# A Mamba-2 kernel on one core: the next block's tokens, B, C and time steps are prepared inside the running block's slots

## The edit

The split tokens get two buffers (`h_hi`, `h_lo` by block parity) and the transposes go through the bank `misc` in place of `pj`. The preparation of the next block is spread: the tokens are transposed at the end of slot 5 and in slot 6 and split in slot 6, the time steps are projected at the end of slot 6, and B and C are projected and convolved in slot 7. B and C are one tile of 128 rows; a DMA copies C to the lower half. The time steps are projected with the tokens as the stationary operand (24 matmuls with 32 columns), so that they need no transpose. The loads, norms and modulations of the next tokens move one or two slots earlier. The products of decays are four scans per block that start at 1. `transpose_b` moves behind the slot's last tile and `take_b` into slot 1. The diff is cut to the matmul and VectorE sides, ScalarE's preparation and the DMA of C.

```diff
-        h_hi = sb("h_hi", [P, KH, T], F32R)
-        h_lo = sb("h_lo", [P, KH, T], F32R)
-
+        h_hi = sb("h_hi", [P, IPB, KH, T], F32R)
+        h_lo = sb("h_lo", [P, IPB, KH, T], F32R)
         cc = sb("cc", [P, 2, T])
-        bb = sb("bb", [NS, T])
+        bc = sb("bc", [P, T])
+        bb = bc[0:NS, :]
...
                 if exists(b, j, 0):
                     if at.st == 0:
-                        wait_apart(sp, s["dat_taken"], 4 * at.i + 4)
+                        sp.wait_ge(s["bc_ready"], 2 * at.i + 2)
+                        sp.dma_start(cc[0:NS, at.q, :], cc[NS:P, at.q, :]).then_inc(s["c_moved"], 16)
+                        wait_apart(sp, s["dat_taken"], 6 * at.i + 6)
                         sp.dma_start(a_dram[at.q], tl[0:HEADS, 0, :]).then_inc(s["decay_stored"], 16)
                         sp.dma_start(p_dram[at.q], tl[0:HEADS, 1, :]).then_inc(s["decay_stored"], 16)
                         wait_apart(sp, s["decay_stored"], 32 * at.i + 32)
...
-                        act.activation(tl[64:96, 0, :], pj[n][64:96, :], ACT.Copy).then_inc(s["dt_copied"], 1)
-                    act.activation(dst, pj[n][0:rows, :], ACT.Identity,
-                                   bias=cb[0:rows, ch:ch + 1], scale=cw[0:rows, ch, TAPS - 1:TAPS]
-                                   ).then_inc(s["bc_init"], 1)
+            def start_bc(i):
+                act.wait_ge(s["bcp_ready"], i + 1)
+                act.activation(bc[:, :], misc[:, :], ACT.Identity,
+                               bias=cb[:, YT:YT + 1], scale=cw[:, YT, TAPS - 1:TAPS]).then_inc(s["bc_init"], 1)
+
+            def finish_bc(i, q):
+                act.wait_ge(s["bc_step"], 4 * i + 4)
+                act.activation(cc[NS:P, q, :], bc[NS:P, :], ACT.Silu).then_inc(s["bc_ready"], 1)
+                act.activation(bb, bb, ACT.Silu).then_inc(s["bc_ready"], 1)
+
+            def decay_exp(i):
+                act.wait_ge(s["dtc"], 8 * i + 8)
+                act.activation(a_t[:, :, :], a_t[:, :, :], ACT.Exp).then_inc(s["da_exp"], 1)
 
             def softplus_parts(i):
                 act.wait_ge(s["a_done"], i + 1)
...
@@ -454,24 +472,17 @@
                 nxt = exists(b, j, at.st - SPI)
                 m, u = At(b, j - 1), At(b, j - 3)
 
+                if nxt and at.st == 7:
+                    softplus_parts(at.i + 1)
                 if out:
                     for t in range(TPS):
...
-                if new and at.st == 0:
-                    act.wait_ge(s["dtc"], 8 * at.i + 8)
-                    act.activation(a_t[:, :, :], a_t[:, :, :], ACT.Exp).then_inc(s["da_exp"], 1)
-                if new and at.st == 0:
-                    for n, dst in ((0, bb[:, :]), (1, cc[:, at.q, :])):
-                        act.wait_ge(s["bc_step"], 8 * at.i + 7 + n)
-                        act.activation(dst, dst, ACT.Silu).then_inc(s["bc_ready"], 1)
-
...
+                        act.wait_ge(s["decay_stored"], 32 * at.i + 32)
                     act.wait_ge(s["o_ready"], SPI * at.i)
                     act.wait_ge(s["ry_done"], at.i)
...
+                    decay_exp(at.i + 1)
+                    finish_bc(at.i + 1, (at.q + 1) % IPB)
 
             run(act, slot)
 
...
+                    halos(YT, 1, s["halo_bc"], 6 * batch)
+                dve.wait_ge(s["bc_init"], i + 1)
+                if q == 0:
+                    dve.tensor_copy(tail[:, YT, :], misc[:, T - TAPS + 1:T]).then_inc(s["bc_step"], 1)
+                else:
+                    dve.wait_ge(s["halo_bc"], 6 * batch + 6)
+                    dve.tensor_tensor(bc[:, 0:TAPS - 1], bc[:, 0:TAPS - 1], halo[:, YT, :], ALU.add).then_inc(s["bc_step"], 1)
+                for k in range(TAPS - 1):
+                    off = TAPS - 1 - k
+                    dve.wait_ge(s["bc_step"], 4 * i + k + 1)
+                    dve.scalar_tensor_tensor(bc[:, off:T], misc[:, 0:T - off], cw[:, YT, k:k + 1], bc[:, off:T],
+                                             ALU.mult, ALU.add).then_inc(s["bc_step"], 1)
+                if q == 0:
+                    dve.sem_inc(s["halo_bc"], 1)
+
+            def split_tokens(i, q, kk):
+                dve.wait_ge(s["ht_ready"], 2 * i + kk + 1)
+                dve.tensor_copy(h_hi[:, q, kk, :], misc[:, :]).then_inc(s["hh_done"], 1)
+                dve.wait_ge(s["hh_done"], 2 * i + kk + 1)
+                dve.tensor_tensor(h_lo[:, q, kk, :], misc[:, :], h_hi[:, q, kk, :].bitcast(F32), ALU.subtract
+                                  ).then_inc(s["hl_done"], 1)
...
             def decays(i):
                 dve.wait_ge(s["dat_ready"], i + 1)
                 wait(dve, s["decay_stored"], 32 * i)
-                dve.tensor_copy(tl[0:HEADS, 0, :], misc[0:HEADS, :]).then_inc(s["dat_taken"], 1)
-                dve.wait_ge(s["dat_taken"], 4 * i + 1)
-                dve.tensor_copy(starts[:, 0::CH], tl[0:HEADS, 0, 0::CH]).then_inc(s["dat_taken"], 1)
-                dve.wait_ge(s["dat_taken"], 4 * i + 2)
-                dve.memset(tl[0:HEADS, 0, 0::CH], 0.0).then_inc(s["dat_taken"], 1)
-                dve.wait_ge(s["dat_taken"], 4 * i + 3)
-                dve.tensor_tensor_scan(tl[0:HEADS, 1, :], tl[0:HEADS, 0, :], starts[:, :], 0.0, ALU.mult, ALU.add
-                                       ).then_inc(s["dat_taken"], 1)
-
-            split_tokens(0)
+                wait(dve, s["o_stored"], 16 * i)
+                dve.tensor_copy(tl[:, 0, :], misc[0:HEADS, :]).then_inc(s["dat_taken"], 1)
+                for c in range(NC):
+                    cut = slice(c * CH, (c + 1) * CH)
+                    dve.tensor_tensor_scan(tl[:, 1, cut], misc[0:HEADS, cut], zero[:, :], 1.0, ALU.mult, ALU.add
+                                           ).then_inc(s["dat_taken"], 1)
+                dve.wait_ge(s["dat_taken"], 6 * i + 1)
+                dve.memset(tl[:, 0, 0::CH], 0.0).then_inc(s["dat_taken"], 1)
...
-                if new and at.st == 0:
-                    time_steps(at.i, at.q)
                 if mid:
                     scans(0)
+                if new and at.st == 1:
+                    take_b()
+                if nxt and at.st == 6:
+                    split_tokens(at.i + 1, (at.q + 1) % IPB, 0)
+                if nxt and at.st == 5:
+                    token_ms(at.i + 1)
...
+                if nxt and at.st == 6:
+                    split_tokens(at.i + 1, (at.q + 1) % IPB, 1)
+                if nxt and at.st == 7:
+                    time_steps(at.i + 1, (at.q + 1) % IPB)
...
                 if new and at.st == 0:
                     take_g()
-                    take_b()
                 if mid:
                     chain_states()
+                if nxt and at.st == 6:
+                    time_step_input(at.i + 1)
                 if nxt and at.st == 7:
-                    split_tokens(at.i + 1)
-                    time_step_input(at.i + 1)
                     conv_bc(at.i + 1, (at.q + 1) % IPB, at.b + (j // SPI + 1) // IPB)
+                if nxt and at.st == 1:
+                    token_norm_a(at.i + 1)
                 if nxt and at.st == 2:
-                    token_norm_a(at.i + 1)
-                if nxt and at.st == 3:
                     token_norm_b(at.i + 1)
-                if nxt and at.st == 6:
-                    token_ms(at.i + 1)
...
-                last.then_inc(s["pj_ready"], 1)
-
-            def transpose_tokens(i):
+                return last
+
+            def transpose_tokens(i, kk):
                 pe.wait_ge(s["hs_done"], 4 * i + 4)
-                for kk, bank in ((0, pj[0]), (1, pj[1])):
-                    for c in range(NC):
-                        last = pe.transpose(bank[:, c * CH:(c + 1) * CH], hs[:, c, kk * P:(kk + 1) * P], ident[:, :])
-                    last.then_inc(s["ht_ready"], 1)
-
-            def project_bc(i, weights=0):
+                if kk:
+                    pe.wait_ge(s["hl_done"], 2 * i + 1)
+                elif not isinstance(i, int) or i:
+                    pe.wait_ge(s["bt_taken"], i)
+                for c in range(NC):
+                    last = pe.transpose(misc[:, c * CH:(c + 1) * CH], hs[:, c, kk * P:(kk + 1) * P], ident[:, :])
+                last.then_inc(s["ht_ready"], 1)
+
+            def project_dt(i, q, weights=0):
+                if weights:
+                    pe.wait_ge(s["w_ready"], weights)
                 pe.wait_ge(s["hl_done"], 2 * i + 2)
-                project(i, 0, weights)
-                project(i, 1, weights)
-
-            def transpose_dt(i):
-                wait_apart(pe, s["dt_copied"], i + 1)
+                cols = slice(P, P + HEADS)
                 for c in range(NC):
-                    last = pe.transpose(misc[:, c * HEADS:(c + 1) * HEADS], tl[64:96, 0, c * CH:(c + 1) * CH],
-                                        ident[64:96, 64:96])
+                    cut = slice(c * CH, (c + 1) * CH)
+                    first = True
+                    for kk in range(KH):
```

(163 more changed lines are left out.)

7 lines of the change are left out of this document (1 added, 6 removed).

## The computation

```python
xz = xn @ in_proj_w.T
z, xBC, dt_proj = xz[..., :D_INNER], xz[..., D_INNER:D_INNER + XBC_LEN], xz[..., D_INNER + XBC_LEN:]
xc = silu(depthwise_conv4(xBC) + conv_b)          # causal, 4 taps
x_conv, B_proj, C_proj = xc[..., :D_INNER], xc[..., D_INNER:D_INNER + D_BC], xc[..., D_INNER + D_BC:]
dt = softplus(dt_proj + dt_bias)
A = -exp(A_log)
# per token and head, as a recurrence:
h = exp(A * dt) * h + dt * x_t * B_t
y = sum_over_states(h * C_t) + D_param * x_t
y = rmsnorm(y * silu(z), mnorm_w) @ out_proj_w.T
```

## Baseline

| | before |
|---|---|
| median of 3 runs | 1719.34 us (1717.92 to 1726.32) |
| the profiled execution, its own time | 1720.22 us |
| its span in the profile | 1718.4 us |
| TensorE matmul busy | 1439.4 us, 84% |
| VectorE busy | 1276.0 us, 74% |
| GpSimd busy | 954.3 us, 56% |
| ScalarE busy | 819.3 us, 48% |
| mean granted TensorE clock, as a share of full speed | 0.913 |

### Its profile

One profiled execution on the slowest core, in us unless ns is written; L12 is line 12 of the kernel. 1 busy time (PEld: TensorE's weight loads), 2 busy tenths in 40 slices (PEclk: granted clock), 3 DMA queues, 4 the chain that ended last, 5 costly groups with the idle time before them and its releaser, 6 DMA issues. The chain is left out here.

```text
span 1718.4 us, 30592 instructions
## 1 busy us (share of the span) xinstructions
PE 1439.4 (84%) x10124; PEld 1147.7 (67%) x10124; DVE 1276.0 (74%) x2418; ACT 819.3 (48%) x2063; POOL 954.3 (56%) x677
## 2 busy tenths in 40 slices
PE   2689788979886998889778979995999399999994
PEld 0467567757664776677557757774777378888884
DVE  6678788978788887887788978888879155555553
ACT  5546445555554555555534655564554333333330
POOL 4158366847772776578456847792667403333212
PEclk7699889989997999899989989997999789999997
DMA  6223132413331322233232313331232321211100
GB/s 223 89 87 101 51 114 78 124 53 111 100 99 59 99 92 93 77 99 100 62 96 87 104 57 114 102 121 41 87 99 87 111 68 55 75 49 55 49 31 25
DMA packets 82137, 147.00 MB, mean 86 GB/s; under 512 B 9272, under 2 KB 46904, under 8 KB 81984
## 3 DMA queue, kind: packets, MB, share of 16 engines
q1 hardware_dynamic: 81984, 145.12, 26.6%
HBM read 131.44 MB, written 13.66 MB: 84 GB/s over the span
## 5 line engine op out<-in xcount | busy, mean ns | idle before, releaser
L343 POOL TENSOR_TENSOR dec<-dec,g_s 128x512 f32<-128x512 f32 x256 | 322.6, 1281 | 441.5 <-DVE w_end L702 441.1
L487 ACT ACTIVATE xw<-xdt,w_end 128x64 f32<-128x64 f32 x1024 | 257.7, 335 | 125.3 <-DVE w_end L702 114.6
L699 DVE TENSOR_TENSOR_SCAN dec<-a_bc,inj 128x512 f32<-128x512 f32 x256 | 297.5, 1203 | 24.1 <-issue 10.3
L822 PE MATMUL pj<-h_hi,w_hi 128*128 128x512 f32 x544 | 254.0, 467 | 58.0 <-DVE xc L620 20.1
L620 DVE SCALAR_TENSOR_TENSOR xc<-pj,cw,xc 128x509 f32<-128x509 f32 (+2 forms) x384 | 257.2, 738 | 0.0
L822 PE MATMUL pj<-h_lo,w_hi 128*128 128x512 f32 x544 | 232.8, 428 | 0.0
L822 PE MATMUL pj<-h_hi,w_lo 128*128 128x512 f32 x544 | 232.6, 428 | 0.0
L952 PE MATMUL oa<-w_o,yb 128*128 128x256 f32 x1024 | 232.1, 380 | 0.0
L952 PEld LDWEIGHTS oa<-w_o,yb 128*128 128x128 f32 x1024 | 193.8, 190 | 29.0 <-issue 0.2
L822 PEld LDWEIGHTS pj<-h_hi,w_hi 128*128 128x128 f32 x544 | 114.1, 210 | 95.2 <-DVE xc L620 33.9
L477 ACT ACTIVATE xc<-pj,cb,cw 128x512 f32<-128x512 f32 x128 | 98.8, 772 | 163.5 <-PE pj L822 162.4
(11 more groups left out here) (183 smaller groups left out, 2612.1 us busy)
## 6 DMA issues: line engine op xcount, KB each, us to landing
a_bc<-decay_scratch SPq DMA_DIRECT2D x128, 512.0 KB, 3.6
p_bc<-product_scratch SPq DMA_DIRECT2D x128, 256.0 KB, 4.0
dec<-w_in SPq DMA_DIRECT2D x17, 256.0 KB, 5.0
xt<-x SPq DMA_DIRECT2D x8, 512.0 KB, 4.7
h_scratch<-xt SPq DMA_DIRECT2D x8, 512.0 KB, 4.6
o_scratch<-o_acc SPq DMA_DIRECT2D x8, 512.0 KB, 4.7
x<-o_scratch SPq DMA_DIRECT2D x8, 512.0 KB, 3.8
hb<-h_scratch SPq DMA_DIRECT2D x8, 512.0 KB, 4.7
```

Source lines behind the costliest of these rows:

```text
L343: pool.tensor_tensor(d, d, g_s[:, m.q, :], ALU.mult).then_inc(s["m_done"], 1)
L487: last = act.activation(xw[:, c, h * HD:(h + 1) * HD], xdt[:, m.buf, c, h * HD:(h + 1) * HD], ACT.Copy, scale=w_end[:, m.buf, c, h:h + 1])
L699: dve.tensor_tensor_scan(dec[:, m.buf, h, :], a_bc[:, h, :], inj[:, :], 0.0, ALU.mult, ALU.add).then_inc(s["scan_done"], 1)
L822: last = pe.matmul(pj[idx % 2][:, :], w[:, kk, cols], h[:, kk, :], start=first, stop=(kk == KH - 1 and w is w_lo))
```

## A guess before measuring

TensorE was taken to bound the steady slots, with a serial chain adding 22.35 us at each block end; 11.3 us saved at seven ends is 79 us, so 1719 less 79 gives 1640 us, range 1595 to 1682.

## Timing with the edit

Change in run time: -2.5%.

The changed kernel takes 1676.15 us (median of 4 runs, 1674.71 to 1679.81) where the kernel before, beside it, takes 1719.41 us: a ratio of 0.9746, 95% interval 0.9727 to 0.9766, or 43 us less. The profiled execution has a span of 1673.9 us (1718.4 before) and a mean granted clock of 0.928 (0.913 before).

What follows compares the result with a forecast made beforehand.

Steps and rivals of the forecast that it cites:

- The bound: Steady slots: TensorE sets the pace at 15.1 us a slot; each of seven block ends costs 22.35 us more, 156 us over all.
- The waits that it named: At block ends, TensorE waits for split tokens, B's convolution and the decays: 17.2, 14.4 and 16.5 us in all.
- What remains at a block's end: Per block end, about 11 of the extra 22.35 us remain and 11.3 go, 79 us over seven ends.
- 5 us of VectorE work that can't be hidden: Block end: of VectorE's 15.8 us extra, about 3 fall away, three slots hide about 2.5 each, some 5 stay.
- 6 us of new waits: Estimated: VectorE waits for the time steps' projection at slot 6's end; scores wait for C's DMA and all decay scans.
- the term for TensorE's own preparation, "overlaps these in part": TensorE's preparation of the next block was said to overlap the remaining VectorE work and new waits in part; no size given.

## Review

### Why the prediction was right in direction and within the range, and its sum was off

The forecast was 1640 us, 79 us less; measured were 1676.15 us, 43 us less, inside the stated range of 1595 to 1682, near its upper end.

**The bound was right.** It said that TensorE sets the pace in the steady slots and that a block's end costs 22.35 us more than a slot of 15.1. The waits that it named (for the split tokens, B's convolution and the decays) are gone from TensorE's waits after.

**What remains at a block's end had the right size, by luck, and mostly another cause.** It left about 11 of the 22.35 us: 5 us of VectorE work that can't be hidden and 6 us of new waits, for the time steps' projection, for the copy of C and for the decay scans. The step from slot 7 to slot 0 measures 26.16 us, 11.1 us above 15.1. But the copy of C holds TensorE for 0.9 us in the whole run, and the decay scans don't show among its waits; VectorE does wait for the time steps' projection, 26.2 us over the seven ends, where it waited 37.1 us for the time steps' transposes before. What holds TensorE is slot 7's convolution, 6.2 us per end: the time steps' chain goes ahead of it on VectorE and takes 8.5 us in place of the 3.17 us it took in the kernel before. The rest goes with the next block's decay transposes and scores, about 1.7 us, and with the granted clock, 0.87 over the step; it was not split further. With the chain moved behind the convolution the kernel took 1643.88 us; with GpSimd's last passes of slot 7 cut to 4 columns of each 512, and the chain left where it is, the chain was back at 3.17 us and TensorE's wait at 0.7 us. The prediction took VectorE's work at the durations it had while GpSimd was idle. The Trainium skill, "SBUF — State Buffer", section "Who interferes with whom", states that a VectorE instruction with two SBUF inputs contends with a GpSimd instruction that reads SBUF, and that VectorE's `tensor_scalar` can take the shared ports too. The trace agrees: sum and `tensor_scalar` went from 0.2 to 0.3 us to 1.2 to 2.35 us, several of them ending with GpSimd's passes, and the reciprocal with its one input stayed at 0.94 us; only the chain's first `tensor_scalar` kept its length, at six of the seven ends.

**The step that failed is the term for TensorE's own preparation, "overlaps these in part", which was given no cost.** That work left the waiting stretch and went into slots where TensorE has no idle time: 8 transposes, 24 narrow matmuls that start 0.11 us apart and one tile of six 0.23 us apart, about 5 us in a block. The step from slot 5 to 6 grew by 1.28 us and the one from slot 6 to 7 by 4.32 us on the mean of eight blocks, 45 us over the loop, with TensorE busy for 19.22 of 19.66 us. About 35 of the 45 us are the work's own length; a part of the rest goes with the granted clock, which was 0.92 in three of the seven steps from slot 6 to 7, each some 1.5 us longer than those at 1.00. Doubling the narrow matmuls, 2.7 us per block, made the kernel 36 us longer, so nothing of it is hidden; the granted clock's fall to half during them adds to it.

**A part was not seen.** The transposes of B moved behind slot 0's tiles, so that TensorE no longer waits for the copy of the scores ahead of two tiles. The prediction left that out. Alone on the kernel before it gave 12 us (ratio 0.9928); undone in the changed kernel it cost 17 us by the medians, 21 us by the ratios. The gain is not larger because TensorE then waits for slot 0's convolution instead, 5.2 to 6.5 us in the second block of each batch: ahead of it VectorE's passes over the block before's last tokens run beside GpSimd, at 1.2 to 2.3 us each.

**The main cause of the measured outcome.** The preparation's serial chain left the blocks' ends, which shortened them by 80 us (65 us of it by the new places alone: with the chain back in series a step over a block's end takes 35.48 us and not 26.16), and 45 us were given back because TensorE's part of it is paid in full in slots where TensorE was already saturated. With the chain put back in series and everything else kept, the kernel took 1692.98 us, so spreading nets 17 to 22 us of the 43; moving the transposes of B carries 12 to 21 us. The rest, at most 14 us, goes with what else the change does (one tile of B and C in place of two, the shorter decay step, earlier norms); none of these was tried by itself. Nor was it tried which of the moved norms makes the step from slot 1 to 2 longer by 0.9 us.

### What to carry to other kernels

A serial preparation that moves into a pipeline's slots gives back its waits, not the work of the engine that sets the pace there: price that work in full before counting the gain. Look also at what the moved passes now stand in front of, and at which engine runs beside them: the durations of an idle stretch don't hold next to a busy GpSimd, and a small chain is best put behind the work that another engine waits for, at a moment when GpSimd itself is waiting. In this kernel moving the chain behind the convolution was worth 32 us more (1676.15 to 1643.88 us).

### What the runs showed of the hardware that was not expected

- VectorE's sums, products and `tensor_scalar` over 128x128 elements took 0.21 to 0.29 us with GpSimd idle and mostly 1.2 to 2.4 us beside it; the three that the two timelines show side by side ended 0.08 to 0.15 us after a pass of GpSimd, so such a chain advances by about one pass for each of GpSimd's. Smaller passes gained nothing there: over 128x16 and 128x32 elements they took 1.18 to 2.28 us beside GpSimd.
- In a run of 48 matmuls with 32 columns each, issued one behind the other, the granted clock fell from the full level (2.4 GHz) to half (1.2 GHz), and the interval from one to the next rose from 0.11 to 0.21 us; TensorE had last waited, for 0.59 us, 6 us before the fall. Behind the 24 such matmuls of the changed kernel the clock fell at three of the seven ends (0.92 over the step) and stayed full at four.
